# Moving the last group's turning, low pass and root into the first rounds of the next stage

**Profiler page.** The page is one execution under the profiler, slowest core; times in us unless marked ns, Lnnn a source line. Parts: engine busy times, 40 slices in busy tenths (PEclk is TensorE's granted clock), DMA queues, the critical chain, the costliest instruction groups (busy, mean ns, idle before and its releaser), DMA issues. The chain is left out here.

```text
span 1317.1 us, 20652 instructions
## 1 busy us (share of the span) xinstructions
PE 1146.1 (87%) x7513; PEld 633.5 (48%) x7528; DVE 837.4 (64%) x1431; ACT 613.6 (47%) x1000; POOL 809.6 (61%) x588
## 2 busy tenths in 40 slices
PE   6999868897798898898998989985569999999995
PEld 5888523343243343333432433423248887777552
DVE  6885375657447646655566566422757887877785
ACT  4443135665566576576565655662412232222221
POOL 2102357789879698698797896793015777666211
PEclk9999978999899999899999989996879999999997
DMA  7332421121131212202202130040422122212431
GB/s 270 117 108 103 110 69 43 31 70 63 46 65 57 72 50 65 65 25 65 65 25 66 37 101 15 1 145 0 161 89 72 65 73 77 76 64 72 160 113 41
DMA packets 69908, 99.16 MB, mean 75 GB/s; under 512 B 12336, under 2 KB 35760, under 8 KB 69808
## 3 DMA queue, kind: packets, MB, share of 16 engines
q1 hardware_dynamic: 60976, 74.77, 19.2%
q0 software_dynamic: 4224, 14.68, 2.9%
q10 hardware_dynamic: 4608, 8.39, 1.7%
HBM read 64.25 MB, written 33.55 MB: 74 GB/s over the span
## 5 line engine op out<-in xcount | busy, mean ns | idle before, releaser
L1058 DVE TENSOR_REDUCE nm<-score 128x1 f32<-128x640 f32 (+6 forms) x352 | 349.3, 1026 | 273.6 <-PE score L949 222.1
L1240 POOL TENSOR_TENSOR base<-base,plain 128x2048 f32<-128x2048 f32 (+2 forms) x80 | 311.5, 3893 | 16.0 <-ACT plain L1182 6.2
L1182 ACT ACTIVATE plain<-score 128x1024 f32<-128x1024 f32 (+3 forms) x288 | 207.7, 736 | 113.3 <-PE score L965 57.6
L960 PE MATMUL score<-q,k 98*128 98x512 bf16 (+7 forms) x768 | 196.7, 342 | 52.9 <-ACT plain L1182 21.5
L1182 ACT ACTIVATE base<-score 128x1024 f32<-128x1024 f32 x96 | 97.6, 1024 | 74.9 <-PE score L965 53.8
L960 PEld LDWEIGHTS score<-q,k 98*128 98x128 bf16 (+1 forms) x768 | 55.4, 100 | 155.9 <-DVE nm L1058 59.5
L978 PE MATMUL acc<-plain,vg 128*32 128x512 f32 (+3 forms) x1152 | 115.6, 475 | 4.8 <-ACT plain L1182 4.7
L944 PE MATMUL score<-k,q 48*128 48x512 bf16 (+3 forms) x512 | 69.9, 352 | 18.3 <-DVE nm L1058 18.2
L1564 PE MATMUL m_b<-m_winh,m_hTh 128*128 128x512 f32 x192 | 83.5, 435 | 0.0
L1564 PE MATMUL m_b<-m_winh,m_hTl 128*128 128x512 f32 x192 | 75.9, 395 | 0.0
L1564 PE MATMUL m_b<-m_winl,m_hTh 128*128 128x512 f32 x192 | 75.8, 395 | 0.0
(11 more groups left out here) (220 smaller groups left out, 2506.1 us busy)
## 6 DMA issues: line engine op xcount, KB each, us to landing
q<-piece_scratch SPq DMA_DIRECT2D x192, 64.0 KB, 2.7
k<-piece_scratch SPq DMA_DIRECT2D x192, 64.0 KB, 2.2
piece_scratch<-n_pieces SPq DMA_DIRECT2D x16, 384.0 KB, 3.0
piece_scratch<-pieces POOLq DMA_DIRECT2D x8, 768.0 KB, 4.0
n_x1in<-in_query SPq DMA_DIRECT2D x16, 256.0 KB, 3.7
v_scratch<-n_v ACTq DMA_DIRECT2D x16, 256.0 KB, 2.2
vg<-v_scratch SPq DMA_DIRECT2D x8, 512.0 KB, 4.6
att_scratch<-y SPq DMA_DIRECT2D x8, 512.0 KB, 3.0
```

The lines of the kernel that those rows point to most:

```text
L960: mm = nc.tensor.matmul(score[k % RING][:, x, t0:HALF], kst[n % SLOTS][c, first + x, j * P:(j + 1) * P], qst[n % SLOTS][c, first + x, h * ...
L1058: nc.vector.tensor_reduce(out, src, AX.X, ALU.max, negate=True).then_inc(s_max, 1)
L1182: nc.scalar.activation(tile_of(n, v)[:, first:first + 2, t0:HALF], score[k % RING][:, :, t0:HALF], ACT.Exp)\
L1240: nc.gpsimd.tensor_tensor(total, total, tile_of(n, v)[:, :, t0:HALF], ALU.add)\
```

**Old kernel.**

| what | value |
|---|---|
| median time | 1314.81 us |
| the profiled execution's time, and its span | 1318.97 us, 1317.1 us |
| PE, DVE, ACT, POOL busy | 87%, 64%, 47%, 61% of the span |
| granted TensorE clock, mean | 0.948 |
| last group: turning, 906.6 to 911.1 | PE 1.09 + 1.11, ACT 4 copies of 0.59 |
| last group: low pass, 911.7 to 923.2 | PE 3.19 + 2.72, then 1.90 + 1.80 |
| last group: squares' sums, 923.4 to 927.1 | PE 1.12 + 1.13, DVE 0.69 + 0.69 |
| last group: root and Newton step, 925.2 to 932.8 | ACT 4 of 0.63, DVE 8 of 0.69 |
| tail: bias product of ln_b, 936.4 to 948.4 | PE 12 float32 products, about 0.86 each at full clock |
| tail: first two products with Wout | PE 12 split products each, 3.3 and 4.2 in all |
| tail: winh, winl, each of four quarters | ACT 1.48, DVE 1.75 |
| tail: load of the first tile, issue to landing | 4.2 |

**Computes.**

```python
def attn_a(query, Wq, Wk, Wv, Wout, lq1, lk1, lq2, lk2, rms_weight):   # H = 16 heads, D = 16, T = 1024
    q, k = rotary(query @ Wq), rotary(query @ Wk); v = query @ Wv
    attn1, attn2 = causal_softmax(q1, k1) @ v, causal_softmax(q2, k2) @ v
    lam = exp(sum(lq1 * lk1)) - exp(sum(lq2 * lk2)) + LAMBDA_INIT
    attn = irfft((rfft(attn1) - lam * rfft(attn2)) * filt)             # a low pass along the tokens
    attn = attn * rsqrt(mean(attn * attn, -1) + EPS) * rms_weight * (1 - LAMBDA_INIT)
    return attn @ Wout

def attn_b(X, ln_w, ln_b, W_in, b_in, W_out, b_out):
    Q, K, V = split((layernorm(X) * ln_w + ln_b) @ W_in + b_in); Q, K = rope(Q), rope(K)
    A = sum(K / norm(K) * V, over tokens)
    return (A[:, None, :] * Q) @ W_out + b_out + X

def ffn(x, router_w, down_w, up_w):                                    # 8 experts, the best 2
    gate = top2(softmax(x @ router_w)); return sum_e(gate_e * (silu(x @ down_e) @ up_e))

x = query                                                              # (2, 1024, 512) float32
x = x + attn_a(layernorm(x), ...)
x = x + ffn(layernorm(x), ...)
x = x + attn_b(layernorm(x), ...)
x = x + ffn(layernorm(x), ...)
```

**Patch.** The last group's turning, low pass, head sums, root and Newton step leave `attention`; `tail` does them in rounds 0 to 3, on banks and buffers that it does not need yet, and stores the group after the load of tile 5. Wout's fold with rms moves to the end of `attention`. The products of tiles 0 and 1 with Wout are made unsplit in float32. W_in is no longer scaled in place: ScalarE scales it as it writes the high part, VectorE as it subtracts, and these, and the bias products, are spread over rounds 0 to 2. The rope table is loaded in four parts behind the tiles 2 to 5, and W_out behind tile 8.

```diff
+class Late:
+
 
 
     def __init__(self, nc, ctx):
         def sb(name, shape, dt=F32):
             return ctx.enter_context(nc.sbuf_tensor(name, shape, dt))
+        self.q, self.k, self.v = sb("m_q", [P, 2, E]), sb("m_k", [P, 2, E]), sb("m_v", [P, 2, E])
+        self.qT, self.sq, self.summed = sb("m_qT", [P, 2, KC, P]), sb("m_sq", [P, E]), sb("m_summed", [P, B, E])
+        self.headsum = sb("headsum", [P, P])
+        self.oT = self.q[:].rearrange("p a e -> p (a e)")
+        self.onat = self.k[:].rearrange("p a (j c) -> p (a j) c", c=P)
+        self.y = self.qT[:].rearrange("p a c t -> p (a c t)")
+        self.onb = self.sq[:].bitcast(BF16).rearrange("p (j c) -> p j c", c=P)
+        bands = self.summed[:].rearrange("p b e -> p (b e)")
+        self.far, self.near = bands[:, 0:3 * HALF // 2].bitcast(BF16), bands[:, 3 * HALF // 2:3 * HALF // 2 + P + 2 * BAND]
...
-    FINAL = [(name, NG - 1, h) for name in LOWPASS for h in range(2)]
-    uses = [e[1] for e in EVENTS if e[0] == "use"] + FINAL
+    uses = [e[1] for e in EVENTS if e[0] == "use"]
...
-            store(NG - 1)
-            sp.wait_ge(s_attdma, 16 * NG)
+            sp.wait_ge(s_attdma, 16 * (NG - 1))
...
-            for name, g, h in FINAL:
-                lowpass(name, g, h, range(PARTS.get(name, 1)))
...
-            g = NG - 1
-            for h in range(2):
-                square(g, h)
-            for h in range(2):
-                ch = Chain(dve, s_chain, Step(None, 0, 2), 6)
-                ch.n = 3 * h
-                dve.wait_ge(s_rs, 4 * g + 2 * h + 2)
-                dve.wait_ge(s_mread, order["square", g, h])
-                r = rs[:, half(h)]
-                ch.link(nc.vector.tensor_tensor(newton[:], r, r, ALU.mult))
-                ch.link(nc.vector.tensor_tensor(newton[:], newton[:], sq[:, half(h)], ALU.mult))
-                ch.link(nc.vector.scalar_tensor_tensor(newton[:], newton[:], 1.5, r, ALU.add, ALU.mult))
-                nc.vector.tensor_tensor(y[:, half(h)], y[:, half(h)], newton[:], ALU.mult).then_inc(s_att, 1)
-                dve.wait_ge(s_att, 2 * g + h + 1)
+            dve.wait_ge(s_ahead, 16 * (KC + 1 + GH + 2))
+            for c in range(KC):
+                nc.vector.tensor_scalar(wo[:, c], wo[:, c], small["rms"][:], 1.0 - LAMBDA_INIT, ALU.mult, ALU.mult)\
+                    .then_inc(s_fold, 1)
...
-            g = NG - 1
-            for h in range(2):
-                turned(g, h)
-            for h in range(2):
-                filtered(g, h)
-            for h in range(2):
-                root(g, h)
...
+        half_bank, half_sq, rs, newton = (t1, b1), (v[:, 0], k[:, 1]), late.oT, v[:, 1]
+        WHOLE, LOW_AT, BIAS_AT, SQUARE_AT = 2, (0, 1), {1: (1,), 2: (2,)}, 2
+        HIGH_AT, REST_AT = {0: (2,), 1: (3,)}, {0: (1,), 1: (2, 3)}
+        ROOT_AT, NEWTON_AT, STORE_AFTER = 2, (2, 3), 5
...
             load_tile(0)
+            load_tile(1)
             for dst, src in consts:
                 sp.dma_start(dst, src, allow_slow_non_contiguous=True).then_inc(s_const, 16)
-            load_tile(1)
             for dst, src in later:
-                sp.dma_start(dst, src, allow_slow_non_contiguous=True).then_inc(s_constb, 16)
-            load_tile(2)
-            load_tile(3)
-            sp.wait_ge(s_wl, 2 * KC)
-            sp.dma_start(wout, a["W_out"].rearrange("(c p) n -> p c n", p=P)).then_inc(s_wout, 16)
-            for t in range(4, 2 * NT):
+                sp.dma_start(dst, src).then_inc(s_constb, 16)
+            for t in range(2, 2 * NT):
+                if t == TB:
+                    sp.wait_ge(s_fd, 16)
                 load_tile(t)
+                if t < 2 + NROPED:
+                    part = slice((t - 2) * TB // NROPED, (t - 1) * TB // NROPED)
+                    sp.dma_start(rope[:, part], turns[:, part]).then_inc(s_rope, 16)
+                if t == STORE_AFTER:
+                    sp.wait_ge(s_fa, 2)
+                    sp.dma_start(att_scr[B * G - 1], late.y).then_inc(s_fd, 16)
+                if t == TB:
+                    sp.wait_ge(s_wl, 2 * KC)
+                    sp.wait_ge(s_bias, 3)
+                    sp.dma_start(wout, a["W_out"].rearrange("(c p) n -> p c n", p=P)).then_inc(s_wout, 16)
...
-            pe.wait_ge(s_fold2, 1)
-            for c in range(KC):
-                for n, b in enumerate((b0, b1, tq)):
-                    mm = mmul(b[:], lnbb[:, c], win[c][:, n * E:(n + 1) * E], start=(c == 0),
+            def half_turn(h):
+                for i in range(4):
+                    mm = nc.tensor.transpose(half_bank[h][:, i * P:(i + 1) * P],
+                                             late.oT[:, (4 * h + i) * P:(4 * h + i + 1) * P], ident[:])
+                mm.then_inc(s_ft, 1)
+
+            def half_low(h):
+                pe.wait_ge(s_fn, 4)
+                for j in range(TB):
+                    off = (h * HALF - j * P) % T
+                    mmul(half_bank[h][:], late.onb[:, j], late.far[:, off:off + HALF], start=(j == 0), stop=(j == TB - 1),
+                         skip_group_check=True)
+                for j, col, t0, cnt in near_windows(h):
+                    mm = mmul(half_bank[h][:, t0:t0 + cnt], late.onat[:, j], late.near[:, col:col + cnt], start=False,
+                              stop=True, skip_group_check=True)
+                mm.then_inc(s_fl, 1)
+
+            def half_square(h):
+                pe.wait_ge(s_fs, 2 * h + 2)
+                mmul(half_bank[h][:], late.headsum[:], half_sq[h], start=True, stop=True).then_inc(s_fq, 1)
+
+            def bias(n):
...
+                if n == 0:
+                    pe.wait_ge(s_fold2, 1)
+                if n == 2:
+                    pe.wait_ge(s_fe, 2)
+                for c in range(KC):
+                    mm = mmul((b0, tq, b1)[n][:], lnbb[:, c], win[c][:, n * E:(n + 1) * E], start=(c == 0),
...
+            for h in range(2):
+                half_turn(h)
+            bias(0)
...
-                if s < NT:
-                    pe.wait_ge(s_aTl, s + 1)
+                if s < WHOLE:
+                    pe.wait_ge(s_in[s], 32)
                     if s >= 1:
                         pe.wait_ge(ex.s_x, s)
+                    for c in range(KC):
+                        mm = mmul(bw[:], aT[:, s, c], wo[:, c], start=(c == 0), stop=(c == KC - 1))
+                    mm.then_inc(s_w, 1)
+                elif s < NT:
+                    if s == WHOLE:
+                        pe.wait_ge(s_wl, KC)
+                    pe.wait_ge(s_aTl, s - WHOLE + 1)
+                    pe.wait_ge(ex.s_x, s)
                     product(bw, aTh[:, s % 2].rearrange("p c t -> p (c t)"),
                             aTl[:, s % 2].rearrange("p c t -> p (c t)"), woh, wol, 0).then_inc(s_w, 1)
+                if s == 1:
+                    pe.wait_ge(s_const, 16 * NCONST)
                 if 0 <= s - 1 < 2 * NT:
                     ex.pe_down(pe, s - 1, hl)
                 if 0 <= s - 2 < 2 * NT:
                     ex.pe_up(pe, s - 2, bu)
+                if s in LOW_AT:
+                    half_low(LOW_AT.index(s))
+                if s == SQUARE_AT:
+                    for h in range(2):
+                        half_square(h)
+                for n in BIAS_AT.get(s, ()):
+                    bias(n)
...
-                vec.tensor_scalar(wo[:, c], wo[:, c], rms[:], 1.0 - LAMBDA_INIT, ALU.mult, ALU.mult)\
-                    .then_inc(s_fold, 1)
...
-            for c in range(KC + 1):
-                if c == 2:
-                    rest_a(0)
-                if c < KC:
-                    dve.wait_ge(s_bias, c + 1)
-                    vec.tensor_scalar(win[c], win[c], lnw[:, c:c + 1], None, ALU.mult).then_inc(s_fold2, 1)
-                if c > 0:
-                    dve.wait_ge(s_wh, KC + c)
-                    vec.tensor_tensor(winl[:, c - 1], win[c - 1], winh[:, c - 1].bitcast(F32), ALU.subtract)\
-                        .then_inc(s_wl, 1)
-            dve.wait_ge(s_const, 16 * NCONST)
-
+            def low_weight(c):
+                dve.wait_ge(s_wh, KC + c + 1)
+                vec.scalar_tensor_tensor(winl[:, c], win[c], lnw[:, c:c + 1], winh[:, c].bitcast(F32), ALU.mult,
+                                         ALU.subtract).then_inc(s_wl, 1)
+
+            def add_bias(n):
+                if n == 0:
+                    dve.wait_ge(s_constb, 16 * NCONSTB)
+                dve.wait_ge(s_bias, n + 1)
+                vec.tensor_tensor(bin_[:, n * E:(n + 1) * E], bin_[:, n * E:(n + 1) * E], (b0, tq, b1)[n][:], ALU.add)\
+                    .then_inc(s_fold2, 1)
+
+            def half_square(h):
+                dve.wait_ge(s_fq, h + 1)
+                vec.tensor_scalar(half_sq[h], half_bank[h][:], EPS, -0.5, ALU.add, ALU.mult).then_inc(s_fe, 1)
+
+            def half_newton(h):
+                ch = Chain(dve, s_chain, Step(None, 0, 2), 6)
+                ch.n = 3 * h
+                dve.wait_ge(s_fr, 2 * h + 2)
+                dve.wait_ge(s_fe, h + 1)
```

(159 more changed lines are left out.)

20 lines of the change are left out of this document (7 added, 13 removed).

**Effect.** Change in run time: -2.6%.

The changed kernel took 1279.78 us (median of 4 runs, 1278.52 to 1283.82) against 1315.57 for the kernel before (4 runs): 35.8 us less, ratio 0.9738, 95% interval 0.9714 to 0.9761. Its profiled execution has a span of 1278.6 us (1280.51 by its own time). The forecast was made from 1314.81, the earlier median of the kernel before; the measured ratio of 0.9738 applied to that is 1280.4.

The account below looks back on a forecast made before the run. No engine's load binds; one chain runs from the last oT to the first projection. That projection comes 30.7 us earlier, round 3 gives back about 3: 28 us off 1314.8, or 1287 us, range 1280 to 1295.

Parts of the forecast that it names:

- The stage's end: From the last group's oT to the tail's first load: 29.4 us leave the path, tail starting near 907.
- The first sum: Start of the tail: first sum at 917.5, 10.5 us into the tail, where it was 18.8.
- The rounds up to the first projection: Tail rounds 0 to 2: moved work fills them, 9, 13.5 and 17.5 us, projection at 957.5, 30.7 us earlier.
- the 6.4 us: Rounds 0 to 2: charge over the old 8.1, 9.9 and 15.6 us for low pass, bias, longer product, squares, Newton steps.
- The give-back in round 3: Round 3: second half's Newton steps (2.9 us) and the wait for the rope table's last quarter give back about 3.
- The later rounds: Tail after round 3: the later rounds of 14.6 us stay the same.

**Why the prediction was right in direction and too cautious in size.**

**The main cause.** The kernel is 35.8 us faster, and 27.1 of that come from the last group's treatment no longer standing between the attention stage and the tail. Before, 29.4 us lay between the last oT and the first load of the tail, with TensorE busy 13.7 of them; now it is 1.0. With the treatment put back at the stage's end, and all else as changed, the kernel took 1306.87 us, against the changed one's 1279.78. The other 8.6 us come with the rest of the change: the first sum (VectorE's addition of tile 0 to its product with Wout) follows the first load after 9.55 us in place of 18.7, and after 9.76 with the treatment put back, so this part does not hang on the move.

**The stage's end: right.** The prediction took 29.4 us off the path, with the tail starting near 907; the traces show 28.4 less. The tail started at 904.27 because the attention stage ended 3.2 us earlier in that profile. This is put down to the execution and not to the change, as the profiled execution of the kernel before ran 3.4 us over its median; no trace shows it directly.

**The first sum: right within 1 us.** Forecast 10.5 us after the first load, measured 9.55. What brought it: with all four quarters of W_in made ahead of round 0 the first sum came at 13.97 and the kernel took 1286.0 us, so 4.4 us come from putting two quarters off. With the products of tiles 0 and 1 split again it came at 10.16, and the first Q sum (the first projection with its bias added) at the same distance as unsplit, 54.80 and 54.83 us after the first load: up to there the unsplit products gave nothing. The remaining 4.7 us (18.7 less 13.97; 0.6 of them by the unsplit product of tile 0) go with VectorE's work ahead of the first sum, 16.1 us before and 9.9 with all four quarters ahead: Wout's scaling (1.67 us) is done at the end of attention, where VectorE idled, and W_in's scaling in place (4 of 1.02 us), which waited for the bias products, is gone. No run parts these.

**The rounds up to the first projection: the step that failed.** The prediction said that the moved work fills the rounds and priced them at 9, 13.5 and 17.5 us, 40 in all; they took 7.24, 11.05 and 14.06, 32.35 in all. That is 7.65 us of the 7.8 by which the gain was larger than the 28 us forecast; the other terms were off by 1 us or less each and about cancel. The step that was mis-sized is the 6.4 us that the prediction put on top of round lengths read from the kernel before (8.1, 9.9 and 15.6, 33.6 in all) for the moved work, the bias products and the unsplit product: together they made this stretch no longer (33.11 us before and 32.35 after, both from the timelines). With the moved work put back at the stage's end it took 32.41 us. That trace had a clock of 0.86 in round 1, which by estimate is worth up to 1.8 us (twelve split products took 4.59 us there, and 2.77 at the full clock), so that at an equal clock the moved work costs at most that much here. The old lengths held two things that the prediction left in or discounted too little. One is idle time of TensorE: it was busy 61%, 63% and 57% of these rounds, 100%, 100% and 88% after. The low pass of round 0, 3.6 us, runs between the end of one product and the turning that waits for VectorE's and GpSimd's norm. At the same clock of 1.00 this round is 7.24 us long with it and 7.23 without it, TensorE being busy for 4.13 of these: so it was with the work back at the stage's end, and with all quarters of W_in made ahead. The other is the clock: granted 0.60, 0.83 and 0.75 before, 1.00 in all three after, so that the work that was there already also became shorter.

Leaving the work out altogether saved nothing. Without any of it the kernel took 1281.24 us; rounds 0 and 1 were 8.68 and 12.30 us long at clocks of 0.80 and 0.86, longer than with it. With turning and low pass alone kept they were 7.24 and 11.06 at 1.00 again. Seven kernels were traced once each. The three that held both halves' low pass in rounds 0 and 1 show 1.00 in both, as does the one with all four quarters of W_in ahead, whose first low pass had run before round 0. Of the three without the low pass none does in both (0.60 and 0.83 before; 1.00 and 0.86 with the work back at the stage's end; 0.80 and 0.86 without it). Two rounds 0 in which TensorE was busy for 57% thus had 1.00, and two that were busy for 61% and 64% had 0.60 and 0.80. Where TensorE was busy throughout a round 0 or 1, the clock was 1.00 each time; where it idled it was lower in most of them, but not in all. That the moved work raised the clock is likely from this, and not shown. The Trainium skill ("TensorE: Matmul & The Clock Gate", section "Part 1: The HAM clock gate") says that the throttled state is the default and activity releases it; the traces agree with 1.00 in every round 0 and 1 that was 100% busy, and the 1.00 in rounds that were 57% busy shows that the busy share of a round alone does not settle it.

**The give-back in round 3: right in size, half right in cause.** The prediction gave 3 us to the second half's Newton steps and the wait for the rope table. From the first projection to the first Q sum the changed kernel takes 12.9 us and the one before 9.0 (987.68, the first projection's start in the timeline, which the chain of waits puts at 988.24, to 996.68), so 3.9. The Newton steps are the main cause: with head sums, root and Newton steps left out the way from the sum of tile 3 to the first Q sum was 10.18 us, as in the kernel before (10.19), against 12.56. In the chain of waits of the changed kernel they stand right ahead of the Q sum.

```profile
955.86 0.61 DVE m_v L1767
956.50 1.13 DVE m_v L1768
957.65 0.70 DVE m_v L1769
958.38 0.70 DVE m_qT L1770
959.10 0.70 DVE m_q L1795
```

The wait for the rope table is there, 4.06 us on GpSimd, and costs nothing that the trace shows: GpSimd's power of tile 1 is done at 953.8, and VectorE, which needs it next, is busy with the gate until 954.08.

```profile
953.07 0.73 POOL L1998 TENSOR_TENSOR m_rr<-m_rr,m_half 128x2 f32<-128x2 f32 x1 [4.06 <-DMA m_rope<-in_c_rope]
...
953.79 0.29 DVE L1378 TENSOR_TENSOR m_ga<-m_e,m_gate 128x128 f32<-128x128 f32 x1
954.12 0.15 DVE L1729 TENSOR_SCALAR m_grow<-m_rr 128x1 f32<-128x1 f32 x1
```

**The later rounds: right.** They were taken as unchanged, and from the first Q sum to the end it is 320.4 us before and 319.5 after. The last 316 us or so of the tail, which none of the edits here touches, differ by up to 3 us between traces (315.4 to 318.5), so this 0.9 tells nothing.

**What stays open.** How much of the clock's rise is owed to the moved work and how much changes from one execution to the next can't be told from one trace of each kernel: two kernels with equal work in round 0 had 1.00 and 0.80 there, 7.23 and 8.68 us.

**What to carry to other kernels.**

Work that stands alone at a stage's end, waiting link by link on its own results, costs its full length; put into the first rounds of the next stage, where each engine waits for others, 29 us of it showed no cost up to the first projection (at most 1.8 us at an equal clock), 3.7 us up to the first Q sum, and 1.3 us by the total times (28.4 us of waiting taken away, 27.1 gained), which vary by more than that. When pricing such a move, do not add the moved work to the old length of a round: subtract the idle time of the engine that takes it, and work out the length of the round at the full clock too, as its low clock may go with the idle time. Preparation of weights belongs ahead of the first round only as far as the first product needs it: two quarters of W_in made too early cost 4.4 us that no later round gave back.

**What the runs showed of the hardware.**

- TensorE work put into a half-idle round did not lengthen it: at a granted clock of 1.00 round 0 took 7.24 us with the first half's low pass in it and TensorE busy throughout, and 7.23 us without it and TensorE busy for 4.13 of them.
- The same work of a round came at different clocks in two traces: round 0 took 7.23 us at 1.00 with the last group's work back at the stage's end, and 8.68 us at 0.80 with that work left out.
- A product of K 512 and 512 columns took 3.45 us as four float32 products and 2.8 to 4.2 us as twelve split ones, the shorter times at the full clock. With the parts still to be made, neither form brought the first Q sum forward (54.83 and 54.80 us after the first load).
- Two activation table loads inside a round, 1.28 us each on ScalarE, delayed nothing that the trace shows: the next instruction of ScalarE still waited 1.0 us for VectorE, and the Newton step that needs the roots began 3.1 us after they were made. The Trainium skill ("ScalarE: Activation LUTs", section "What ACT_TABLE_LOAD costs") states about 1283 ns for the load itself, and the trace agrees with 1.28 us.
